# Attention and experts on one core: the chain behind each batch moves into the units of the next, maxima run 16 tiles ahead, and the experts get one stretch

## The chip, the cores and the metric

One core of one Trainium2 chip. The time is that of the core in device microseconds, as the median of several runs; lower is better. Times inside a run come from one profiled execution.

## What is computed

Input x has 16 batches of 512 tokens with 128 features. The kernel computes, in fp32,

```python
xn = _layernorm(x)
x = x + attention(xn) + experts(xn)

# attention: 16 heads of width 8
scores = jnp.einsum('bhqd,bhkd->bhqk', q, k) / scale
attn = jax.nn.softmax(scores, axis=-1)
out = jnp.einsum('bhqk,bhkd->bhqd', attn, v)
out = out.reshape(b, n, -1) @ Wo.T + bo

# experts: 8 of them, the two best of each token
gate_weights = jax.nn.softmax(x @ gate_w + gate_b, axis=-1)
topk_vals, topk_idx = jax.lax.top_k(gate_weights, 2)
h = gelu(x @ w1 + b1); h = gelu(h @ w2 + b2); expert_out = h @ w3 + b3
```

The 8192 tokens go twice each to one of 8 experts, by slots: 72 expert tiles of 256 slots.

## The kernel before

**Staging.** A run-up normalises all tokens, projects q, k and v of all batches and parks them in DRAM, computes the gates and the slots of the tokens (`route` on POOL, `place_experts` on VectorE, L1168 ff.), and computes the row maxima of batch 0. Then `body(b)` runs for b = 0 to 15 on every engine, each with its own program order.

**A batch.** q and k are split into three bf16 parts and stacked to 72 rows (`split` on POOL for batch b+3, then by DMA to DRAM and back as `qstack`, `kstack`, with the rows of quad q read as soon as quad q of the same buffer is used up). The softmax needs the row maximum of the scores ahead of the scores with keys on the partitions. So batch b does two streams: 64 maxima tiles of batch b+1 (a tile: one head, 128 queries; four matmuls side by side into one bank, then one `reduce_max` on VectorE, L1078), and 16 units of its own. A unit is a quad of 4 heads by 128 keys: scores in two halves into psS (four banks), an exp for each half on ScalarE (L789), and one unit later PV (`pv_unit`, L839), which accumulates into psV over 8 units. The maxima tiles go round three banks, psM 0, psM 1 and psX: tile i waits for the reduction of tile i-3 (`max_tiles`, L816). They are spread over 15 units, some 4.3 in each.

**Between two batches.** All engines walk the list `AUX` (L224): `max_turn` (maxima of b+1, split by VectorE, turned into psX, copied to mT, and by SyncE to DRAM and back into three more rows of `qstack`), `pv_last` (the PV of unit 15 and ScalarE's copy of psV), `out0` to `out3` (transposes of the result, divided by its denominators on VectorE, L1104 and L1108), `att_turn` (the attention rows turned, ScalarE's copy L719), `wo` (the output projection, L873) and its sum with x and bias on VectorE (L1115, `s_res`). The next batch's second half of scores, and its tiles behind the first, wait for parts of this.

**Experts.** Batches 5, 6 and 7 each have 24 expert tiles behind their units: `slot_turn`, `up`, `mid0`, `mid1`, `down`. The chain is spread between these tiles there. POOL scatters the tokens to slots during batches 0 to 4 (L582), gathers them again behind batch 7 (L612), and `combine(g)` weighs both rows of each token, adds them to the attention's result and leaves it for SyncE to store. `paced`, `scatter_unit`, `gather_unit` and `combine_unit` say in which unit. `combine(15)` stands behind the last batch.

**Queues.** SyncE alone issues the plain DMAs, in program order: it waits for each thing in turn (parked rows, `s_st` for used rows, `s_mT` for the maxima, `s_comb` for a store).

## Time and profile before

| | |
|---|---|
| median of 3 runs | 1232.46 us (1226.59 to 1245.22) |
| the profiled execution's own time | 1232.89 us |
| its span | 1231.1 us |
| TensorE busy | 1129.2 us (92%) |
| VectorE busy | 819.5 us (67%) |
| ScalarE busy | 708.1 us (58%) |
| POOL busy | 533.4 us (43%) |
| granted clock of TensorE, mean | 0.942 of full |

A row of a timeline has the start and the time of a group of instructions of one line, merged where they follow each other (x8: eight of them), and in brackets how long the engine was idle before it and what ended that. PE is TensorE, DVE is VectorE, ACT is ScalarE, SPq the queue of SyncE. A matmul is recorded somewhat longer than the distance to the next one. PEclk is the granted share of TensorE's clock over the stretch: 1.00 is 2.4 GHz, 0.50 is 1.2 GHz.

### The profile page before, as it was taken

The page shows a single profiled execution, that of the slowest core. Times are in us where ns is not written, and L with a number is a line of the kernel's source. Part 1 is how long each engine was busy: PE and PEld are TensorE (multiplying, and loading weights), DVE is VectorE, ACT ScalarE, POOL GpSimd, SP SyncE. Part 2 cuts the span into 40 slices and gives each one's busy share as a digit, 9 for nine tenths or more (in the row PEclk, how much of TensorE's full clock was granted, in tenths as well). Part 3 has the DMA queues.
Part 4 walks back from the last instruction along what each step waited for, and adds up shares of the span by engine and source line. Part 5 has one row for each costly group of instructions (what it writes and reads, how often), then busy time and mean ns, then how long its engine had stood idle before and what let it go on. Part 6 is the DMA issues. An engine that isn't in the chain of part 4 may idle for free.

```text
span 1231.1 us, 30289 instructions
## 1 busy us (share of the span) xinstructions
PE 1129.2 (92%) x12514; PEld 599.7 (49%) x12514; DVE 819.5 (67%) x1611; ACT 708.1 (58%) x932; POOL 533.4 (43%) x637
## 2 busy tenths in 40 slices
PE   4879889899898999999999999998989889898985
PEld 2433334333333469854888379853433334333422
DVE  7798879696787942277223932277969689686910
ACT  3524657575565754466445754475747567474764
POOL 3434768586766200030000200047857687844621
PEclk9997899898988999999999999999989899798987
DMA  4975364543536467755785568636355454633100
GB/s 158 306 254 165 110 194 117 169 154 115 177 101 199 140 197 233 229 164 149 224 227 159 173 196 233 206 104 184 93 170 165 110 160 127 175 83 80 45 21 9
DMA packets 134830, 193.11 MB, mean 157 GB/s; under 512 B 13718, under 2 KB 107766, under 8 KB 134646
## 3 DMA queue, kind: packets, MB, share of 16 engines
q1 hardware_dynamic: 125990, 173.35, 46.9%
...
## 4 chain that ended last, share of the span: by engine, by line
PE 84%; DVE 9%; ACT 3%; DMA 2%; issue 1%; POOL 1%; SPq 0%; POOLq 0%; DVEq 0%; ACTq 0%
PE psS L810 18%; PE psV L839 17%; PE psM L810 13%; PE psS L907 10%; PE psX L810 6%; PE psS L920 5%; PE psS L896 5%; DVE mx L1078 4%; PE psV L873 2%; PE psS L888 1%; DVE att L1108 1%; ACT probs L789 1%; PE psS L942 1%; PE psS L938 1%; PE psV L804 1%
## 5 line engine op out<-in xcount | busy, mean ns | idle before, releaser
L789 ACT ACTIVATE probs<-psS 128x1024 f32<-128x1024 f32 x512 | 497.4, 1021 | 226.6 <-PE psS L810 223.7
L1078 DVE TENSOR_REDUCE mx<-psM 128x1 f32<-128x512 f32 x688 | 448.9, 682 | 53.9 <-PE psM L810 43.8
L810 PE MATMUL psS<-qstack,kstack 75*32 75x512 bf16 x4096 | 329.9, 403 | 2.0 <-ACT probs L789 1.7
L839 PE MATMUL psV<-probs,v_s 128*32 128x512 f32 x2048 | 275.6, 615 | 0.6 <-ACT probs L789 0.6
L810 PE MATMUL psM<-kstack,qstack 72*32 72x512 bf16 x2752 | 267.8, 403 | 9.0 <-DVE mx L1078 9.0
L1078 DVE TENSOR_REDUCE mx<-psX 128x1 f32<-128x512 f32 x336 | 228.9, 681 | 11.3 <-PE psX L810 6.9
L612 POOL DMA_INDIRECT w_e<-slot_outs,slots x128 | 122.1, 954 | 218.7 <-ACT probs L789 188.4
L810 PEld LDWEIGHTS psS<-qstack,kstack 75*32 75x32 bf16 x4096 | 111.1, 101 | 124.2 <-issue 28.1
L810 PEld LDWEIGHTS psM<-kstack,qstack 72*32 72x32 bf16 x2752 | 75.2, 99 | 195.2 <-DVE mx L1078 122.5
L582 POOL DMA_INDIRECT slot_rows<-xn,slots x128 | 123.2, 962 | 63.4 <-ACT probs L789 33.7
L907 PE MATMUL psS<-h,w_e 128*128 128x256 f32 x576 | 147.6, 380 | 1.7 <-ACT h L724 1.7
L810 PE MATMUL psX<-kstack,qstack 72*32 72x512 bf16 x1344 | 137.1, 398 | 1.7 <-DVE mx L1078 1.7
L601 POOL TENSOR_TENSOR v_s<-v_f,bv_s 128x512 f32<-128x512 f32 x16 | 20.6, 1285 | 268.1 <-DMA v_f<-v_rows 267.8
L729 ACT ACTIVATE h<-psS,w_e 128x256 f32<-128x256 f32 x144 | 68.2, 473 | 111.7 <-PE psS L907 111.7
L1127 DVE TENSOR_TENSOR ys<-psS,w_e 128x256 f32<-128x256 f32 x72 | 30.5, 424 | 133.4 <-PE psS L920 133.4
L907 PEld LDWEIGHTS psS<-h,w_e 128*128 128x128 f32 x576 | 98.4, 190 | 10.7 <-ACT h L724 2.9
L839 PEld LDWEIGHTS psV<-probs,v_s 128*32 128x32 f32 x2048 | 62.2, 114 | 51.4 <-issue 4.1
L810 PEld LDWEIGHTS psX<-kstack,qstack 72*32 72x32 bf16 x1344 | 36.8, 99 | 83.5 <-DVE mx L1078 43.1
L724 ACT ACTIVATE h<-psS,w_e 128x256 f32<-128x256 f32 x144 | 60.3, 470 | 27.9 <-PE psS L896 27.9
L920 PE MATMUL psS<-w_e,h 128*128 128x128 f32 x576 | 75.9, 275 | 0.0
L920 PEld LDWEIGHTS psS<-w_e,h 128*128 128x128 f32 x576 | 74.2, 192 | 2.8
L896 PE MATMUL psS<-xT,w_e 128*128 128x256 f32 x288 | 73.9, 379 | 0.0
...
## 6 DMA issues: line engine op xcount, KB each, us to landing
...
```

Source lines behind the costliest of these rows:

```text
L582: pool.indirect_dma_start(out=xs_d, out_offset=bass.IndirectOffsetOnAxis(ap=slots[:, k, t:t + 1], axis=0), in_=xn[:, t, :], in_offset=None ...
L612: pool.indirect_dma_start(out=gathered[g % 2][:, CH * k + c, :], out_offset=None, in_=ys_d, in_offset=bass.IndirectOffsetOnAxis(ap=slots[: ...
L724: act.activation(h1[:, c, :], psS[:, 0, c * SLOT:(c + 1) * SLOT], ACT.Gelu, bias=w_e[t % WBUFS][:, BIAT + c:BIAT + c + 1]).then_inc(s_h1, 1)
L729: act.activation(h2[:, c, :], psS[:, MID_BANKS[c], 0:SLOT], ACT.Gelu, bias=w_e[t % WBUFS][:, BIAT + 2 + c:BIAT + 3 + c]).then_inc(s_h2, 1)
L789: act.activation(probs[:, u % CH, 2 * half:2 * half + 2, :], psS[:, 2 * half:2 * half + 2, :], ACT.Exp, scale=SCALE).then_inc(s_exp, 1)
L810: mm = pe.matmul(dst[32 * n:32 * (n + 1), :], lhsT[:, 32 * n:32 * (n + 1)], rhs, start=True, stop=True, tile_position=(0, 32 * n))
L839: mm = pe.matmul(psV[32 * j:32 * (j + 1), :], v_s[par][:, kc, at:at + 32], probs[:, u % CH, j, :], start=(kc == 0 and not second), stop=(k ...
L896: mm = pe.matmul(psS[:, 0, c * SLOT:(c + 1) * SLOT], w[:, c * P:(c + 1) * P], xT[t % 2][:, :], start=True, stop=True)
L907: mm = pe.matmul(psS[:, MID_BANKS[c], 0:SLOT], w[:, at:at + P], h1[:, k, :], start=(k == 0), stop=(k == 1))
L920: mm = pe.matmul(psS[:, 2, c * P:(c + 1) * P], h2[:, k, c * P:(c + 1) * P], w[:, at:at + D], start=(k == 0), stop=(k == 1))
L1078: dve.reduce_max(mx[:, c, col:col + 1], max_banks[(CH * h + c) % 3], AX.X).then_inc(s_mx, 1)
L1127: dve.tensor_tensor(ys[t % XBUFS][:, :, :], psS[:, 2, 0:2 * D].rearrange("p (c d) -> p c d", d=D), w[:, None, :].to_broadcast([P, 2, D]), ...
```

## The change

- The list between batches is gone. `chain(b, u)` puts the parts of batch b-1 behind units of batch b: `pv_last` in unit 0, `out0` and `out1` in unit 1, `out2` and `out3` in unit 2, `att_turn` in 3, `wo` in 4. They write to psX (`turned_out`, `out_bank`) instead of psV, psM and psX. Only behind batch 15 the old order stands (`LAST_CHAIN`).
- The maxima run ahead by `LEAD` = 16 tiles: batch b does tiles 16 to 63 of b+1 in units 0 to 11, four in each, turns those maxima in unit 12 and does tiles 0 to 15 of b+2 in units 12 to 15. The first 16 tiles of batch 1 come in the run-up, on TensorE between the last projections and the first scores, on VectorE ahead of `place_experts`.
- `max_bank`: for batches from 2 on, tiles 0 to 35 alternate between the two banks of psM, and tiles from 36 (unit 5) go round all three.
- All 72 expert tiles stand behind batch 5, with `pv_last` ahead of them and the rest of the chain in batch 6.
- `place_experts` is cut in three: `find_spares` comes in unit 6 of batch 1, `find_experts` in unit 6 of batch 2.
- SyncE writes and reads back the row of maxima at quad 2, ahead of the rows of that quad, and loads `xres` at quad 0 behind the sum of the batch before. The gathers have a pace of 9 units instead of 7, `combine(g)` comes in unit 6 of batch g+1 or later.
- For batch 15, `fold` adds the weighed expert rows to `xres` during the batch, and VectorE's last sum goes to the output buffer.

```diff
-MOE0, MOE1, PER = 5, 8, 24
+MOE0, MOE1, PER = 5, 6, 72
...
-        MAX_UNITS = 15
+        MAX_END = 12
...
-        AUX = ["max_turn", "pv_last", "out0", "out1", "out2", "out3", "att_turn", "wo"]
-        def between(b, moe):
...
-            steps = aux[0:2] + [("slot_turn", 0), ("slot_turn", 1), ("up", 0)]
-            aux = aux[2:]
+        CHAIN = {1: ("out0", "out1"), 2: ("out2", "out3"), 3: ("att_turn",), 4: ("wo",)}
+        LAST_CHAIN = ("pv_last", "out0", "out1", "out2", "out3", "att_turn", "wo")
+        def chain(b, u):
+            return CHAIN.get(u, ()) if b else ()
...
@@ -236,11 +237,35 @@
                 steps.append(("mid1", t))
                 if t + 1 < PER:
                     steps.append(("up", t + 1))
-                if t == 0 or len(aux) >= PER - t:
-                    steps.append(aux.pop(0))
                 steps.append(("down", t))
-            return steps + aux
+            return steps
+        def is_moe(b):
+            return MOE0 <= b < MOE1
+        LEAD = QUAD * CH
+        def max_stream(b, u):
+            if u < MAX_END:
+                g, lo, n, at, last = b + 1, LEAD, 4 * HEADS, u, MAX_END
+            else:
+                g, lo, n, at, last = b + 2, 0, LEAD, u - MAX_END, UNITS - MAX_END
+            first, end = (lo + (n - lo) * k // last for k in (at, at + 1))
+            return (g, first, end) if g < NB else (g, 0, 0)
+        FREE_X = LEAD + 5 * (4 * HEADS - LEAD) // MAX_END
+        def max_bank(g, i):
+            return i % 3 if g < 2 or i >= FREE_X else i % 2
+        def same_bank_free(g, i):
+            n = 4 * HEADS * g + i - 1
+            while n >= 0 and max_bank(n // (4 * HEADS), n % (4 * HEADS)) != max_bank(g, i):
+                n -= 1
+            return n + 1
         def pairs(v):
...
             return slice(first + q % 2, first + 2 * QUAD, 2)
-        def turned_out(c):
+        def turned_out(b, c):
+            if has_next(b):
+                return psX[:, 2 * P * (c % 2):2 * P * (c % 2 + 1)]
             return (psV[:, :], psM[:, 1, :], psM[:, 0, :], psX[:, :])[c]
...
-        PACE = 7
...
         def combine_unit(g):
-            at = max(gather_unit(g) + 7, UNITS * (g + 1) + 1)
-            return at if at % UNITS < 12 else at - at % UNITS + UNITS
+            at = max(gather_unit(g) + 7, UNITS * (g + 1) + 6)
...
                     sp.dma_start(v_f[:, :], v_d[b + 1]).then_inc(s_v_in, 16)
-                sp.wait_ge(s_res, AHEAD + b)
-                sp.dma_start(xres[:, :, :].rearrange("p c d -> p (c d)"),
...
+                    for g in stored(b, q) if has_next(b) else ():
+                        store_out(g)
+                    if b + 2 < NB:
                         sp.wait_ge(s_st, 2 * UNITS * b + 2 * CH * (q + 1))
+                    if q == 2 and has_next(b):
+                        write_max(b + 1, 1 - par)
+                        read_max(b + 1, 1 - par)
+                    if b + 2 < NB:
                         read_rows(par, q)
-                        if q == 2 and has_qk(b):
-                            write_rows(b + 3, i + (par + 3) // 2, 1 - par)
-                elif has_next(b):
-                    for q in range(HEADS // QUAD):
-                        for g in stored(b, q):
-                            store_out(g)
-                    write_max(b + 1, 1 - par)
-                    read_max(b + 1, 1 - par)
+                    if q == 0:
+                        sp.wait_ge(s_res, AHEAD + b)
+                        sp.dma_start(xres[:, :, :].rearrange("p c d -> p (c d)"),
+                                     x_v[bass.ds(b, 1)].rearrange("b p k -> (b p) k")).then_inc(s_xres, 16)
+                    if q == 2 and has_qk(b):
+                        write_rows(b + 3, i + (par + 3) // 2, 1 - par)
                 for t in range(PER if moe else 0):
...
             def store_out(g):
-                sp.wait_ge(s_comb, g + 1)
+                if has_next(g):
+                    sp.wait_ge(s_comb, g + 1)
...
             def add_bias(b):
                 pool.wait_ge(s_xres, 16 * (b + 1))
-                pool.tensor_tensor(xres[:, :, :], xres[:, :, :], bo_s[:, None, :].to_broadcast([P, CH, D]),
-                                   ALU.add).then_inc(s_xb, 1)
+                ins = pool.tensor_tensor(xres[:, :, :], xres[:, :, :], bo_s[:, None, :].to_broadcast([P, CH, D]),
+                                         ALU.add)
+                if has_next(b):
+                    ins.then_inc(s_xb, 1)
+                else:
+                    ins.then_inc(s_half, 1)
+                    fold(b)
+            def fold(g):
+                pool.wait_ge(s_gath[g % 2], 16 * 2 * CH * (g // 2 + 1))
+                for k in range(2):
+                    rows = gathered[g % 2][:, CH * k:CH * (k + 1), :]
+                    for c in range(CH):
+                        t = CH * g + c
+                        pool.tensor_scalar(rows[:, c, :], rows[:, c, :], (gate1, gate2)[k][:, t:t + 1], 0.0,
+                                           ALU.mult, ALU.add).then_inc(s_weigh, 1)
+                    pool.wait_ge(s_weigh, CH * (2 * g + k + 1))
+                    pool.wait_ge(s_half, g + 1 + k)
+                    pool.tensor_tensor(xres[:, :, :], xres[:, :, :], rows, ALU.add) \
+                        .then_inc((s_half, s_xb)[k], 1)
...
             batches(body)
-            combine(NB - 1)
...
                         act.wait_ge(s_st, 2 * UNITS * b + 2 * u + half + 1)
-                        if u >= CH and half == 0:
+                        if UNITS * b + u >= CH and half == 0:
                             act.wait_ge(s_pvu, UNITS * b + u - CH + 1)
                         act.activation(probs[:, u % CH, 2 * half:2 * half + 2, :],
                                        psS[:, 2 * half:2 * half + 2, :], ACT.Exp, scale=SCALE).then_inc(s_exp, 1)
+                    if u == 0 and b and not is_moe(b - 1):
+                        step("pv_last", None, b - 1)
+                    for kind in chain(b, u):
+                        step(kind, None, b - 1)
                     if u == UNITS // 2:
                         act.wait_ge(s_pvu, UNITS * b + u)
+                        if b:
+                            act.wait_ge(s_wo, b)
                         act.activation(ot[:, 0, :], psV[:, :], ACT.Copy).then_inc(s_ot, 1)
-                for kind, t in between(b, moe):
+                for kind, t in moe_steps() if moe else ():
                     step(kind, t, b)
             batches(body)
+            for kind in LAST_CHAIN:
+                step(kind, None, NB - 1)
...
-            def max_tiles(g, pair, par, first, last):
+            def max_tiles(g, first, last):
                 for i in range(first, last):
                     q, c = i // (QUAD * CH), i % CH
-                    h = head(q, i // CH % QUAD)
+                    h, par = head(q, i // CH % QUAD), g % 2
                     if i % (QUAD * CH) == 0:
-                        pe.wait_ge(s_stack[par][q], 32 * (pair + 1))
-                    if i >= 3:
-                        pe.wait_ge(s_mx, 4 * HEADS * g + i - 2)
-                    quarters(max_banks[i % 3], qstack[par][0:STACK, h, c * P:(c + 1) * P],
+                        pe.wait_ge(s_stack[par][q], 32 * (g // 2 + 1))
+                    if same_bank_free(g, i):
+                        pe.wait_ge(s_mx, same_bank_free(g, i))
+                    if g >= 2 and max_bank(g, i) == 2 and i < FREE_X + 3:
+                        pe.wait_ge(s_res, AHEAD + g - 1)
+                    quarters(max_banks[max_bank(g, i)], qstack[par][0:STACK, h, c * P:(c + 1) * P],
                              kstack[par][0:STACK, h, :]).then_inc(s_mxmm, 1)
...
                         pe.wait_ge(s_ot, 2 * b + 2)
-                    elif c == 1 and has_next(b):
-                        pe.wait_ge(s_mx, 4 * HEADS * (b + 2))
-                    elif c == 3 and has_next(b):
-                        pe.wait_ge(s_mT, b + 2)
-                    dst = turned_out(c)
+                    if has_next(b):
+                        if c == 0:
+                            pe.wait_ge(s_mT, b + 2)
+                        elif c == 2:
+                            pe.wait_ge(s_norm, CH * b + 2)
+                    elif c == 3:
+                        pe.wait_ge(s_res, AHEAD + b)
+                    dst = turned_out(b, c)
                     for q in range(HEADS // QUAD // 2):
                         mm = pe.transpose(dst[:, q * P:(q + 1) * P], ot[:, q, c * P:(c + 1) * P], ident_s[:, :])
                     mm.then_inc(s_outt, 1)
                 elif kind == "att_turn":
                     pe.wait_ge(s_norm, CH * (b + 1))
-                    turn_rows(psV[:, :], att, s_att)
+                    turn_rows(out_bank(b), att, s_att)
...
-                max_tiles(0, 0, 0, n, n + 1)
+                max_tiles(0, n, n + 1)
                 while done < (n + 1) * len(BESIDE_MAX) // (4 * HEADS):
                     run_up(*next(beside))
                     done += 1
...
             pe.wait_ge(s_kf, NB)
...
             pe.wait_ge(s_mT, 1)
...
             def body(b, i, par, moe):
                 pe.wait_ge(s_mrow, 16 * (b + 1))
-                tiles = [min(4 * HEADS, 4 * HEADS * u // MAX_UNITS) for u in range(UNITS + 1)]
                 for u in range(UNITS):
                     q, kc = u // CH, u % CH
-                    cuts = [min(tiles[u] + n, tiles[u + 1]) for n in range(3)] + [tiles[u + 1]]
+                    g, first, last = max_stream(b, u)
+                    cuts = [min(first + n, last) for n in range(3)] + [last]
                     for half in range(2):
-                        if u == 0 and half == 1:
-                            if moe:
-                                pe.wait_ge(s_y, AHEAD + PER * (b - MOE0))
-                            elif b >= MOE1:
-                                pe.wait_ge(s_y, AHEAD + ETILES)
-                        if u:
+                        if u == 0 and half == 1 and MOE0 < b <= MOE1:
+                            pe.wait_ge(s_y, AHEAD + PER * (b - MOE0))
+                        if b or u:
                             pe.wait_ge(s_exp, 2 * UNITS * b + 2 * u + half - 1)
                         for j in range(2 * half, 2 * half + 2):
                             h = head(q, j)
                             mm = quarters(psS[:, j, :], kstack[par][0:SROWS, h, kc * P:(kc + 1) * P],
                                           qstack[par][0:SROWS, h, :])
                         mm.then_inc(s_st, 1)
-                        if u == 0 and half == 0 and b:
-                            pe.wait_ge(s_norm, CH * b)
-                        if has_next(b):
-                            max_tiles(b + 1, i + (par + 1) // 2, 1 - par, cuts[half], cuts[half + 1])
+                        max_tiles(g, cuts[half], cuts[half + 1])
                     if u:
                         pv_unit(b, par, u - 1)
-                    if has_next(b):
-                        max_tiles(b + 1, i + (par + 1) // 2, 1 - par, cuts[2], cuts[3])
-                for kind, t in between(b, moe):
+                    elif b and not is_moe(b - 1):
+                        pv_unit(b - 1, 1 - par, UNITS - 1)
+                    max_tiles(g, cuts[2], cuts[3])
+                    for kind in chain(b, u):
+                        step(kind, None, b - 1, 1 - par)
+                    if u == MAX_END and has_next(b):
+                        step("max_turn", None, b, par)
+                for kind, t in moe_steps() if moe else ():
                     step(kind, t, b, par, moe)
             batches(body)
+            for kind in LAST_CHAIN:
+                step(kind, None, NB - 1, (NB - 1) % 2)
...
-                    src = turned_out(c)[:, 0:2 * P].rearrange("p (h e) -> p h e", e=SECOND)
-                    dve.wait_ge(s_outt, CH * b + c + 1)
+                    src = turned_out(b, c)[:, 0:2 * P].rearrange("p (h e) -> p h e", e=SECOND)
+                    dve.wait_ge(s_outt, CH * b + (c // 2 * 2 + 2 if has_next(b) else c + 1))
...
+                    total = xn[:, CH * b:CH * (b + 1), :]
+                    if not has_next(b):
+                        dve.wait_ge(s_out[b % 2], 16 * (b // 2))
+                        total = outbuf[b % 2]
+                    dve.tensor_tensor(total, out_bank(b).rearrange("p (c d) -> p c d", d=D),
                                       xres[:, :, :], ALU.add).then_inc(s_res, 1)
...
+            def find_spares():
+                count = sums[:, 1, 0:NE]
...
+            def find_experts():
...
             step("max_turn", None, -1, 1)
+            max_tiles(1, 0, LEAD)
             place_experts()
             def body(b, i, par, moe):
                 for u in range(UNITS):
-                    if has_next(b):
-                        max_unit(b + 1, u)
-                if has_next(b):
-                    split_max(b + 1)
-                for kind, t in between(b, moe):
+                    if u == MAX_END and has_next(b):
+                        split_max(b + 1)
+                    max_tiles(*max_stream(b, u))
+                    for kind in chain(b, u):
+                        step(kind, None, b - 1, 1 - par)
+                    if u == MAX_END and has_next(b):
+                        step("max_turn", None, b, par)
+                    if (b, u) == (1, 6):
+                        find_spares()
+                    if (b, u) == (2, 6):
+                        find_experts()
+                for kind, t in moe_steps() if moe else ():
                     step(kind, t, b, par, moe)
             batches(body)
+            for kind in LAST_CHAIN:
+                step(kind, None, NB - 1, (NB - 1) % 2)
```

## Rows read from the trace of the kernel before

**Rows 1.** The page, the chain that ended last: share of the span by engine

```profile
PE 84%; DVE 9%; ACT 3%; DMA 2%; issue 1%; POOL 1%; SPq 0%; POOLq 0%; DVEq 0%; ACTq 0%
```

**Rows 2.** Between first scores: stretch, its us, busy PE, PEld, DVE, ACT, POOL, PEclk

```profile
121.47:178.61 57.14, 49.10 (x666) 20.50 (x666) 47.66 (x86) 33.36 (x36) 44.20 (x49) 0.93 0.49 150
178.61:229.43 50.82, 47.02 (x665) 19.87 (x664) 43.22 (x78) 32.84 (x35) 37.87 (x40) 0.97 0.50 152
229.43:283.82 54.39, 50.33 (x665) 20.33 (x665) 43.84 (x78) 32.95 (x35) 37.30 (x39) 0.91 0.49 149
...
392.67:534.11 141.44, 139.19 (x1193) 100.16 (x1192) 64.54 (x126) 78.14 (x133) 9.62 (x10) 0.97 0.63 187
...
670.92:807.54 136.62, 134.54 (x1194) 98.73 (x1193) 63.90 (x126) 77.94 (x134) 9.62 (x10) 1.00 0.65 194
```

**Rows 3.** Timeline of TensorE in batch 2 (start, us, engine, line, operation)

```profile
247.58 1.03 PE L839 MATMUL psV<-probs,v_s 128*32 128x512 f32 x8
248.44 0.39 PE L810 MATMUL psX<-kstack,qstack 72*32 72x512 bf16 x4
...
250.17 1.03 PE L839 MATMUL psV<-probs,v_s 128*32 128x512 f32 x8
```

**Rows 4.** Timeline of TensorE between batches 2 and 3, idle time in brackets

```profile
276.21 0.38 PE L852 MATMUL psX<-ident_b,mparts 128*48 128x128 bf16 x4 [1.17 <-DVE mparts L1091]
...
278.31 0.44 PE L865 MATMUL psV<-ident_s,ot 128*128 128x128 f32 x2 [0.72 <-ACT ot L716]
...
280.88 0.66 PE L804 MATMUL psV<-ident_s,att 128*128 128x128 f32 x4 [1.48 <-DVE att L1108]
282.23 1.66 PE L873 MATMUL psV<-wo_s,ot 128*128 128x128 f32 x8 [0.69 <-ACT ot L719]
```

**Rows 5.** Timelines of VectorE and TensorE: reductions, a freed bank, the split of maxima

```profile
85.49 1.28 DVE L1078 TENSOR_REDUCE mx<-psM 128x1 f32<-128x512 f32 x2
...
86.83 0.40 PE L810 MATMUL psM<-kstack,qstack 72*32 72x512 bf16 x4 [0.20 <-DVE mx L1078]
...
274.86 0.22 DVE L1084 TENSOR_SCALAR mparts<-mx 128x64 bf16<-128x64 f32 x1
...
276.63 0.42 DVE L1098 COPY mT<-psX 48x512 bf16<-48x512 bf16 x1 [0.57 <-PE psX L852]
```

**Rows 6.** By tile max_rows: who waited for it (us, times)

```profile
  PE psS L810: 0.4, 1
```

**Rows 7.** Timelines of VectorE (place_experts) and TensorE behind the run-up

```profile
112.27 1.06 DVE L1171 TENSOR_REDUCE xT<-w_e 128x8 f32<-128x512 f32 x1
...
120.19 1.25 DVE L1191 TENSOR_TENSOR xT<-spare_j,xT 128x128 f32<-128x128 f32 x1
...
126.41 1.28 DVE L1078 TENSOR_REDUCE mx<-psM 128x1 f32<-128x512 f32 x2
...
127.15 0.62 PE L810 MATMUL psM<-kstack,qstack 72*32 72x512 bf16 x4 [3.98 <-DVE mx L1078]
```

**Rows 8.** Timeline of TensorE in the experts: `down` of two tiles

```profile
628.49 1.05 PE L920 MATMUL psS<-w_e,h 128*128 128x128 f32 x8
...
632.20 1.05 PE L920 MATMUL psS<-w_e,h 128*128 128x128 f32 x8
```

**Rows 9.** Timeline of ScalarE in batch 15

```profile
1207.96 3.77 ACT L789 ACTIVATE probs<-psS 128x1024 f32<-128x1024 f32 x4 [0.18 <-PE psS L810]
1211.92 1.94 ACT L789 ACTIVATE probs<-psS 128x1024 f32<-128x1024 f32 x2 [0.18 <-PE psS L810]
```

**Rows 10.** Timeline of the end: the last sum and the last store

```profile
1222.18 0.69 DVE L1115 TENSOR_TENSOR xn<-psV,xres 128x512 f32<-128x512 f32 x1 [3.96 <-PE psV L873]
...
1228.59 0.34 SPq L486 DMA_DIRECT2D out<-w_e  x1
```

**Rows 11.** Busy time in two stretches of the run-up (columns as in rows 2)

```profile
81.00:88.00 7.00, 4.68 (x39) 2.14 (x40) 6.63 (x12) 1.28 (x2) 3.79 (x3) 1.00 0.60 220
88.00:100.00 12.00, 12.00 (x54) 3.93 (x54) 8.71 (x14) 1.97 (x3) 1.27 (x1) 0.51 0.49 137
```

47 lines of the change are left out of this document (25 added, 22 removed).

## The prediction

> **What bounds the kernel now.** I read the chain that ended last first: TensorE holds 84% of it, VectorE 9% [rows 1]. Then the busy time between the first scores of one batch and of the next [rows 2]. A plain batch takes 50.82 us where TensorE's granted clock averages 0.97 and 54.39 where it averages 0.91; the only difference is how long the clock stays at 1.2 instead of 2.4 GHz, so a dip costs up to 3.6 us. Third, the timeline of TensorE inside a batch [rows 3]: a unit with four maxima tiles takes 2.60 us (247.58 to 250.17): PV 0.86, and 1.74 left for eight pieces of one shape, four maxima tiles and the scores of four heads, so 0.217 each. TensorE has no pause there, so the inside of a batch is bound by its instructions: 16 x (0.87 + 0.86) + 64 x 0.217 = 41.6 us. Fourth, the timeline between two batches [rows 4]: from the turned maxima at 276.21 to the next scores at 283.82, with waits of 1.17, 0.72, 1.48 and 0.69 us. Beside some 3.0 us of real work (turned maxima 0.35, transposes 1.1, att_turn 0.55, wo 0.9; the last PV belongs to the 41.6), some 6 us per boundary are latency of ScalarE and VectorE, and behind them the clock has fallen.
>
> **What the change removes.** The chain of batch b (PV, out0 to out3, att_turn, wo) goes into units 0 to 4 of batch b+1, and the turned maxima into unit 12; no boundary without work is left, except around the experts and at the end. Without waits a batch would take 41.6 + 3.0 = 44.6 us. The pause that carries the clock down goes too; the longest new stretch with waits, unit 12, still computes for more than half of its time (below).
>
> **What it adds: waits for a bank.** psX is now the chain's, so the tiles of units 12 to 15 and 0 to 4 have two banks, not three. VectorE takes a tile each 0.60 us (two in 1.28, one being 0.68), and TensorE starts on the freed bank 0.06 us behind the end (86.77 to 86.83); with a tile's 0.40 us and 0.05 us to the next reduction, a bank turns round in 1.19 us [rows 5]. Stepping a four-tile unit (scores, tile, scores, tile, PV, tile, tile) with these: the first tile after 0.43 us of scores finds its bank in use until 0.75, a wait of 0.31; the others find theirs free. So 2.91 us instead of 2.60 in such a unit. Units 1 and 2 end on VectorE with two normalisations each, about 0.5 us apiece (four in the 2.1 us between the transposes and att_turn [rows 4]); that makes the third and fourth tiles of unit 2 wait 0.65 in all. Stepped so, units 1 to 4 wait 1.3 together, unit 0 0.3. In unit 12 VectorE first ends tile 63 (whose bank tile 0 wants: 0.9), then splits the maxima, 1.2 us from 274.86 [rows 5]: 0.55 more, so 1.5; units 13 to 15 0.7. Together 3.8 us, and a batch 44.6 + 3.8 = 48.4. Bounds: nothing (44.6) to a VectorE that is late by each insertion in full: four normalisations 2.0, the split 1.2, the copy of the maxima 0.4, the sum 0.7 and nine times 0.31, 7.1 (51.7). I keep 3.8, because the tiles of one unit need only 2.4 of VectorE's time and it catches up.
>
> ScalarE gets three copies of 0.6 us into units in which it works 1.94 of 2.6; hidden. If it weren't, they would cost 1.8 a batch. The DMA pair for the row of maxima starts from the copy in unit 12, some 7.6 us ahead of the first scores; before it had 6.8 (277.05 to 283.82) and TensorE waited once, 0.4 us [rows 6]. Hidden. SyncE issues it ahead of the rows of quad 2, which aren't read until unit 4. The load of xres now waits for the sum of b-1, at the end of unit 4, and add_bias wants it in unit 8, some 8 us on; if it were late, it would hold up POOL alone. POOL is busy for 37 to 44 us a batch in the stretch with scatters [rows 2], more with the pauses of issue; at 48.4 it is nearly full, but its results (v, split rows, bias) are wanted 12 units or more after they are due. Hidden, at nothing, unless it falls more than some 30 us behind.
>
> **The run-up gets worse.** VectorE did place_experts from 112.27 to 126.41, 9.2 us of it under TensorE's last projections; TensorE then waited 3.98 us at 127.15 [rows 7]. Now VectorE has to reduce 16 tiles first, which TensorE issues only behind the projections, at 121.5. They run at VectorE's pace: tile 15 goes out near 130.0 (121.5 + 0.45 + 12 x 0.60 + 0.74). Only then come scores (+8.5), and VectorE goes on to place_experts, now without its two last parts: 7.9 us (112.27 to 120.19), from 131.5 to 139.4. TensorE has three banks to fill and stops at tile 19 until 140.1. The two parts taken out (6.2 us together, 120.19 to 126.41) stand in unit 6 of batches 1 and 2, where the filled banks cover some: 5.5 us are left. In batch 0 there remain 41.6 less 0.87, 0.65 and the last PV of 0.86, or 39.2, waits of unit 12 on 2.2 with the turned maxima's 0.35 (2.5), and, since TensorE stood for 8 us, a clock dip: 3.6. Batch 1 starts at 140.1 + 39.2 + 2.5 + 3.6 = 185.4, 6.8 later than before. POOL's slot numbers wait for the same part of place_experts; the scatters start later by about as much, yet have until batch 5 ends. Bounds: no dip and half the two parts covered (-6), or a clock that is low from the 16 tiles on and a dip twice as long (+4).
>
> **Experts.** A tile costs 3.71 us (628.49 to 632.20 [rows 8]), TensorE without pause. A batch with 24 took 136.62 [rows 2]; less 24 x 3.71, 41.6 and 3.0 that leaves 3.0 for the entry, 1.2 of it the split. One stretch of 72 is 266.8 and some 2 for its one entry. With three plain batches, 3 x 48.4 + 268.8 = 414.0, where before the three took 414.9 (392.67 to 807.54 [rows 2]): two entries fewer, but before, the tiles already covered the chain. Nothing gained.
>
> **The end.** Batch 14 has no tiles in its last four units: 48.4 less 3.5, 0.35 and 2.2, plus 0.9 since ScalarE then leads: 43.2. Batch 15 is ScalarE's: four exps and their pause 3.77 + 0.18 for two units [rows 9], 31.6, three copies 1.8, waits 0.5; with the first scores 34.4. Then as before 9.0 us to the end of the last sum (1213.86 to 1222.87), and the store right behind it. The combine on POOL between 1222.87 and 1228.59, 5.7 us, leaves the path: fold does it from unit 8, with some 16 us left in the batch, behind the combine of batch 14 from unit 6. From the store's issue to the end 2.5 [rows 10].
>
> **Sum.** 185.4 + 4 x 48.4 + 5.5 = 384.5; + 414.0 = 798.5; + 6 x 48.4 + 43.2 = 1132.1; + 34.4 + 9.0 + 0.1 + 2.5 = 1178.1 us of span, 1231.1 before. The profiled run's own time was 1.8 above its span, 1232.89, and the median is 1232.46: so 1180 us, 4.3% less.
>
> **Rivals.** *The clock dips all the same.* Between 81 and 88 us TensorE was busy 67%, with small waits for VectorE, and behind that ran at 0.51 of the clock [rows 11]. Unit 12 now holds 2.6 us of work in 4.1. If a dip follows it each batch, 3.0 to 3.6 us come back 14 times: about 1225, no change. Against it: the waits are short and the next units full. The Trainium skill (TensorE: Matmul & The Clock Gate, A second HAM failure mode: psum-queue depth-cycling) tells of this, a kernel whose small pauses between bank turns made the clock swing; by that rule this rival would be the forecast. The trace agrees in the run-up, and differs inside the batches.
>
> *TensorE and VectorE hold each other up more than stepped*, the upper bound of 51.7: 3.3 x 14 = 46 on top, 1226, no change. VectorE's 43 to 44 us a batch against 48.4 speak for some of it.
>
> *Slower: SyncE is blocked.* It serves stores and waits for POOL's combine in the same order as the row of maxima. If combine is more than 2.6 us late at unit 12, each batch from 6 on, and POOL's backlog delays the split rows in batches 0 to 4, the first scores wait. It decides from 5.9 us of wait at each of 13 boundaries (77 us, 1257); at 8 us it is 1284. POOL is free for a quarter or more of each batch before, which speaks against.
>
> *Better: the waits vanish*, 44.6 a batch: 1180 - 14 x 3.8 = 1127.
>
> **Chances.** Forecast (46.5 to 50 a batch, 1153 to 1203) 0.62; better than that 0.08; dips 0.12; held up 0.11; slower 0.07. The range, 1148 to 1222, takes in the forecast and most of the cases in which dips or hold-ups come in part of the batches, some 0.8 in all. Faster by over 2% (below 1208; 2% is about what a measurement of this kernel can tell) has 0.62 + 0.08 and 0.08 from such partial cases, 0.78; same 0.16; slower 0.06.
>
> **What would show it.** Distances between the first scores of two batches near 48.4, granted clock 1.00 in them; TensorE waits of 0.3 in units 12 to 4 and 1.5 in unit 12, none in 5 to 11; first scores at 130, a wait of 8 us behind them; 72 expert tiles at 3.71; the last store right behind the last sum. It is wrong if batches take over 51 us, if the clock is below 0.97 in them, or if the first scores of a batch wait for the DMA of the maxima.

## The result

| | kernel before | changed kernel |
|---|---|---|
| median, us | 1229.91 (4 runs, 1226.59 to 1245.22) | 1195.60 (4 runs, 1187.44 to 1199.80) |
| ratio, 95% interval | | 0.9722 (0.9648 to 0.9795) |
| span of the profiled run, us | 1231.1 | 1185.5 |

The change makes the kernel 2.8% faster; 1180 was forecast, 15.6 us less than it took. In two later groups of runs, on two different chips, it took 1193.89 and 1195.30 (ratios below). A median here is over all executions, while a ratio leaves out those over 1.5% above the fastest of their kernel, so it need not be the quotient of two medians. Two gaps make up the 15.6: 7.4 us lie inside the profiled execution (1185.5 against 1178.1), and the other 8.2 between that execution, the fastest of the four, and the median.

The page of the changed kernel: busy time, granted clock in 40 slices, and the chain that ended last.

```profile
PE 1104.3 (93%) x12513; PEld 594.1 (50%) x12514; DVE 826.8 (70%) x1611; ACT 706.7 (60%) x928; POOL 534.0 (45%) x637
...
PEclk9997799999999999999999999999999999999999
...
PE 77%; DVE 16%; ACT 2%; issue 2%; DMA 1%; SPq 1%; POOL 0%
```

Against [rows 1] VectorE's share of the chain has nearly doubled, and ScalarE's is down: the latencies between the batches are gone, and what TensorE still waits for is a reduction. Behind the run-up no slice shows a low clock; the one dip there (a dip is a stretch at half clock, 0.50), in batch 2, is too short for a slice to show. By stretch, between first scores, as in [rows 2]:

```profile
130.29:183.01 52.72, 46.54 (x641) 21.32 (x637) 47.26 (x86) 31.96 (x33) 39.22 (x44) 0.88 0.27 74
183.01:232.07 49.06, 46.90 (x668) 19.27 (x664) 44.72 (x82) 33.09 (x35) 36.29 (x39) 1.00 0.53 157
232.07:285.85 53.78, 48.58 (x668) 19.78 (x664) 47.74 (x84) 33.20 (x35) 42.74 (x45) 0.97 0.48 148
285.85:334.42 48.57, 46.72 (x668) 19.27 (x664) 44.22 (x78) 33.09 (x35) 31.33 (x34) 1.00 0.54 157
334.42:384.55 50.13, 46.90 (x668) 19.25 (x664) 45.72 (x78) 33.09 (x35) 39.99 (x42) 1.00 0.54 161
384.55:705.02 320.47, 315.66 (x2260) 259.79 (x2253) 105.93 (x223) 164.63 (x326) 14.66 (x16) 1.00 0.75 221
...
1045.98:1094.40 48.42, 46.70 (x668) 19.67 (x664) 43.92 (x78) 33.09 (x35) 24.78 (x34) 1.00 0.48 136
1094.40:1139.33 44.93, 43.11 (x604) 18.40 (x596) 35.25 (x64) 32.57 (x35) 23.12 (x28) 1.00 0.22 59
```

A plain batch takes 48.4 to 48.9 us at a clock of 1.00, where before it took 50.82 at 0.97 or 54.39 at 0.91 [rows 2]. All stages, from the first scores in the traces:

| stage, us | before | forecast | profiled run | a second run |
|---|---|---|---|---|
| to the first scores | 121.5 | 130.0 | 130.3 | 137.7 |
| batch 0 | 57.1 | 55.4 | 52.7 | 52.7 |
| batches 1 to 4 | 214.1 | 199.1 | 201.5 | 200.3 |
| batch 5 and the experts | 141.4 | 317.2 | 320.5 | 320.3 |
| batches 6 to 13 | 590.4 | 387.2 | 389.4 | 390.4 |
| batch 14 | 53.9 | 43.2 | 44.9 | 44.6 |
| batch 15 to the end | 52.7 | 46.0 | 46.2 | 45.6 |
| span | 1231.1 | 1178.1 | 1185.5 | 1191.5 |

(Before, 48 of the 72 expert tiles lie in batches 6 and 7.) "A second run" is the profiled one of the unchanged file in a later group (`after_same_chip`): what sets it apart is the run-up, 7.4 us.

### The profile page after: what moved, and what is told of

Read it like the earlier page. It is cut to its first block, busy times and chain, and to the rows that moved or that the text cites. A ratio compares the mean times of both kernels' runs of the same rounds, so it can differ in the third digit from the quotient of the medians.

```text
span 1185.5 us, 30419 instructions
## 1 busy us (share of the span) xinstructions
PE 1104.3 (93%) x12513; PEld 594.1 (50%) x12514; DVE 826.8 (70%) x1611; ACT 706.7 (60%) x928; POOL 534.0 (45%) x637
## 4 chain that ended last, share of the span: by engine, by line
PE 77%; DVE 16%; ACT 2%; issue 2%; DMA 1%; SPq 1%; POOL 0%
PE psV L899 16%; PE psS L866 14%; PE psM L866 14%; DVE mx L1143 12%; PE psS L971 10%; PE psS L984 5%; PE psS L960 5%; PE psX L866 3%; PE psX L937 1%; PE psS L1002 1%; PE psS L1006 1%; PE psS L952 1%; ACT probs L837 1%; PE psV L1013 1%; PE psX L929 1%
## 5 line engine op out<-in xcount | busy, mean ns | idle before, releaser
L1143 DVE TENSOR_REDUCE mx<-psM 128x1 f32<-128x512 f32 x856 | 552.9, 684 | 72.8 <-PE psM L866 60.9
L866 PE MATMUL psM<-kstack,qstack 72*32 72x512 bf16 x3424 | 320.0, 386 | 38.8 <-DVE mx L1143 33.0
L866 PE MATMUL psS<-qstack,kstack 75*32 75x512 bf16 x4096 | 314.5, 382 | 2.2 <-ACT probs L837 1.8
L899 PE MATMUL psV<-probs,v_s 128*32 128x512 f32 x2048 | 267.8, 596 | 0.6 <-ACT probs L837 0.6
L866 PEld LDWEIGHTS psM<-kstack,qstack 72*32 72x32 bf16 x3424 | 93.1, 95 | 286.3 <-DVE mx L1143 198.3
L866 PEld LDWEIGHTS psS<-qstack,kstack 75*32 75x32 bf16 x4096 | 106.1, 97 | 102.1 <-ACT probs L837 14.7
L1143 DVE TENSOR_REDUCE mx<-psX 128x1 f32<-128x512 f32 x168 | 114.7, 683 | 11.0 <-PE psX L866 7.6
L866 PE MATMUL psX<-kstack,qstack 72*32 72x512 bf16 x672 | 69.5, 394 | 6.0 <-DVE mx L1143 6.0
L657 POOL TENSOR_SCALAR w_e<-w_e,gate 128x128 f32<-128x128 f32 x120 | 42.6, 374 | 64.0 <-ACT probs L837 63.8
L1190 DVE COPY xT<-psS 128x256 f32<-128x256 f32 x72 | 30.6, 425 | 50.5 <-PE psS L952 50.4
```

The source lines that it names most:

```text
L657: pool.tensor_scalar(rows[:, c, :], rows[:, c, :], (gate1, gate2)[k][:, t:t + 1], 0.0, ALU.mult, ALU.add).then_inc(s_weigh, 1)
L866: mm = pe.matmul(dst[32 * n:32 * (n + 1), :], lhsT[:, 32 * n:32 * (n + 1)], rhs, start=True, stop=True, tile_position=(0, 32 * n))
L899: mm = pe.matmul(psV[32 * j:32 * (j + 1), :], v_s[par][:, kc, at:at + 32], probs[:, u % CH, j, :], start=(kc == 0 and not second), stop=(k ...
L1143: dve.reduce_max(mx[:, i % CH, col:col + 1], max_banks[max_bank(g, i)], AX.X).then_inc(s_mx, 1)
```

## Where the time is won and lost inside a batch

Unit 12 of batch 3 in the changed kernel, the timeline of TensorE:

```profile
321.59 0.61 PE L866 MATMUL psS<-qstack,kstack 75*32 75x512 bf16 x8
323.03 0.40 PE L866 MATMUL psM<-kstack,qstack 72*32 72x512 bf16 x4 [0.83 <-DVE mx L1143]
...
324.76 0.93 PE L866 MATMUL psM<-kstack,qstack 72*32 72x512 bf16 x8
325.62 0.40 PE L914 MATMUL psX<-ident_b,mparts 128*48 128x128 bf16 x4
325.95 0.40 PE L866 MATMUL psS<-qstack,kstack 75*32 75x512 bf16 x4
```

One visible wait, then the turned maxima without a pause. From first scores to first scores the units of a plain batch measured 3.01, 3.62, 3.75, 3.37, 3.80, seven of 2.60, 4.20, 2.61, 2.93, 2.93 us. Over instructions (2.60 a unit, 3.0 for the chain and the turned maxima) that is 0.4 of waiting in unit 0, 1.5 in units 1 to 4, 1.3 in unit 12 and 0.7 in 13 to 15: 3.9 in all against the 3.8 of the stepping.

In two or three batches of each profile of the changed kernel unit 12 took 5.9 (in the edited ones, where the split itself stayed as it is, in none to four). VectorE, POOL and TensorE in batch 12:

```profile
1032.53 0.94 POOL L641 DMA_INDIRECT w_e<-slot_outs,slots  x1 [0.30 <-issue]
1032.92 1.93 DVE L1149 TENSOR_SCALAR mparts<-mx 128x64 bf16<-128x64 f32 x1
...
1033.49 1.29 POOL L668 TENSOR_TENSOR xres<-xres,bo_s 128x512 f32<-128x512 f32 x1
...
1034.88 0.22 DVE L1151 SCALAR_TENSOR_TENSOR mr<-mx,mparts 128x64 f32<-128x64 f32 x1
...
1036.25 0.40 PE L866 MATMUL psM<-kstack,qstack 72*32 72x512 bf16 x4 [1.31 <-DVE mx L1143]
```

The first operation of the split, 0.20 us elsewhere, lasts 1.93 and ends 0.06 behind POOL's addition to xres. In batches 0 and 4 it is the same (1.89 and 1.90), and it need not be the same operation: any of the four that falls into the addition, or up to 0.7 us ahead of it, ends 0.05 to 0.10 behind it. In batches 8 and 9 the operation began 0.7 into the addition and lasted 0.62; unit 12 took 4.65 there, which is why plain batches range from 48.4 to 48.9. `bias_first` below tests this. The Trainium skill (SBUF — State Buffer, Who interferes with whom) describes a port pair that VectorE and GpSimd (POOL) share under an exclusive lock: the one that issues first has it for its whole instruction, and the other is fully blocked. The trace agrees as to the end of the wait. It differs in the order: the VectorE operation is recorded as starting 0.57 us ahead of the addition and still ends behind it. That the lock is the cause is likely, not shown; the runs show only that the addition is.

## Experiments

Twelve kernels ran, ten edited ones and the changed kernel twice, in three groups on three chips. The kernel before had medians of 1230.58, 1239.60 and 1230.94 in them, so a run is compared with others of its group, or by stages of its profile. Behind each median stands the ratio to the kernel before of the same group, with its 95% interval. The first group (kernel before 1230.58) holds the first four.

**Unchanged.** The changed kernel again.

> The changed kernel once more, unaltered, to see what sets its own spread of 1187 to 1200 us. Theory: the slower executions are those in which TensorE's clock falls to half behind a stall in some batches; the spans of the four runs so far go with the mean granted clock (1185.5 us at 0.982, 1191.9 at 0.978, 1197.9 at 0.968, 1195.5 at 0.966). Then a profile with a clock under 0.98 shows the same waits as before in every unit (about 3.0, 3.6, 3.75, 3.4, 3.8 us in units 0 to 4, 4.2 to 4.7 in unit 12), and the extra time sits in units behind a stall, at half clock. Rival: the extra time is wait for a DMA or for POOL at full clock; then some unit is long with the clock at 1.00.

1193.89 us, 0.9727 (0.9643 to 0.9811). Its profiled run had a mean clock of 0.981 and took 1188.3 us, 2.8 more than that of the result, and most of its units were the same. Batch 1 took 50.85 and had a unit 12 of 5.97 at a clock of 1.00, as the rival has it (the section above has the cause). Batches 2 and 12 took 54.84 and 51.75, with dips behind a stall, as the theory has it.

**The kernel before with one stretch of 72 expert tiles.**

```diff
-MOE0, MOE1, PER = 5, 8, 24
+MOE0, MOE1, PER = 5, 6, 72
-        PACE = 7
+        PACE = 9
```

> The kernel before with one part of the change alone: all 72 expert tiles behind batch 5 (and gathers and combines paced for that). Theory: the chain of two batches loses its cover by expert tiles and becomes two boundaries of 9 us, with a clock dip behind some; two entries are saved. Batches 5 to 7 were 414.9 us; they become 41.5 + 266.8 + 6.3 for the batch with the experts and 50.8 to 54.4 each for two plain ones, 416 to 423. So 1 to 8 us slower than before, about 1236. Rival: the one long stretch is itself a gain (fewer entries, table loads and waits), 6 us faster or more; then a part of the gain of the whole change came from it.

1242.54 us, 1.0108 (1.0016 to 1.0200); batches 5 to 7 took 318.81 + 50.15 + 53.90 = 422.9, before 414.9. In the old order the long stretch alone loses: two more boundaries stand without tiles.

**The 16 tiles beside the last projections.**

```diff
-            for kind, g in BEHIND_MAX:
+            for k, (kind, g) in enumerate(BEHIND_MAX):
                 run_up(kind, g)
+                if k == 0: pe.wait_ge(s_mT, 1)
+                max_tiles(1, LEAD * k // n, LEAD * (k + 1) // n)   # n = len(BEHIND_MAX)
-            max_tiles(1, 0, LEAD)
```

> The changed kernel with the first 16 tiles of batch 1 laid between the nine last projections instead of behind them. Theory: what the run-up lost was the order (VectorE idle for 9.6 us ahead of the tiles, then tiles at VectorE's pace of 0.60 us with nothing else on TensorE). The first scores come at 125 instead of 130.3, VectorE's place_experts ends near 130 instead of 136.3, and batch 1 starts 6 us earlier; the rest stays, so 6 us faster, 4 to 9. Rival: the wait for place_experts behind the first scores just grows by what the start gains, since VectorE is the bound there; then under 2 us. Second rival: place_experts gets POOL beside it again and takes 7.9 us, not 4.8: then 3 us less of the gain.

1192.83 us, 0.9684 (0.9592 to 0.9776), 1 us from the unchanged one. Missed. Timeline of TensorE:

```profile
119.16 0.59 PE L914 MATMUL psX<-ident_b,mparts 128*48 128x128 bf16 x4 [1.16 <-DVE mparts L1159]
119.68 2.08 PE L1002 MATMUL psS<-probs,wq_s 128*128 128x512 f32 x2
...
127.41 1.13 PE L1002 MATMUL psS<-probs,wq_s 128*128 128x512 f32 x2
...
136.76 0.60 PE L866 MATMUL psS<-qstack,kstack 75*32 75x512 bf16 x8
...
143.52 0.62 PE L866 MATMUL psM<-kstack,qstack 72*32 72x512 bf16 x4 [5.01 <-DVE mx L1146]
```

The first scores come 17.6 us behind the turned maxima, in the changed kernel 18.8: 1.2 won, where 5 was expected. The first projections take 2.08 us and the later ones 1.13: up to 126.4 us this stretch ran at half the clock. In `best` below, where it ran so for only 3.4 us, the same order takes 15.9, 2.9 less than the changed kernel's 18.8. The wait for place_experts behind the scores is longer, 5.01 instead of 3.60, but costs nothing against the changed kernel: the tile that waits goes out 6.8 us behind the first scores in both (143.52 less 136.76, and 137.09 less 130.29).

**A third bank for tiles 4 to 19.**

```diff
+            if g >= 2 and X_FROM <= i < X_TO:      # 4, 20
+                return (i + 1) % 3
+                    if g >= 2 and i == X_FROM:
+                        pe.wait_ge(s_mT, g)
             # out0 waits for the reduction of tile 19 of batch b+2
```

> The changed kernel with psX as a third bank for tiles 4 to 19 (units 13 to 15 and 0), in which the chain does not need it. Theory: the 0.3 us by which units 14, 15 (2.93) and 0 (3.01) are longer than a three-bank unit (2.60) is the wait for one of only two banks. They become 2.60 and 2.65, unit 13 stays, so 1.0 us for each of 14 batches, 14 us faster. Rival: VectorE as a whole sets that pace (it is behind after the split of the maxima), and the waits only move: units 14 to 0 get shorter, units 1 and 2 longer by as much, and the total changes by under 4 us.

1187.35 us, 0.9660 (0.9571 to 0.9749). Units 14, 15 and 0 fell to 2.60, as expected; unit 13 rose from 2.61 to 3.34. Tile 4 takes psX, where the turned maxima stand until VectorE has copied them. A batch: 47.90, 0.5 won instead of 1.0. In batch 4 a unit 12 of 5.52 was followed by a dip of 10.2 us, and that batch took 53.81.

**The second group** (another chip, kernel before 1239.60): the third bank from tile 8, which leaves unit 13 alone.

```diff
-        X_FROM, X_TO = 4, 20
-                return (i + 1) % 3
+        X_FROM, X_TO = 8, 20
+                return i % 3
```

> The changed kernel with three banks for the maxima tiles 8 to 19 (units 14, 15 and 0) while tiles 0 to 7 keep two. In the profile with tiles 4 to 19 on three banks units 14, 15 and 0 fell from about 3.0 to 2.60 us, but unit 13 rose from 2.61 to 3.34 since tile 4 waited for the copy of the turned maxima. If that wait was the whole loss, unit 13 is back at 2.61 and a batch takes 48.43 - 0.33 - 0.33 - 0.41 = 47.4 us, 1.06 less than the changed kernel, about 14 us over the kernel (1178 to 1184). Rival: units 1 and 2 hand the gain back (3.0 -> 3.5 there), since VectorE's two normalisations and four tiles set their end: then 47.9 a batch, -7 us, 1187, as with tiles 4 to 19.

1181.87 us, 0.9574 (0.9495 to 0.9653). Stretches between first scores:

```profile
983.67:1031.18 47.51, 46.24 (x668) 20.25 (x664) 43.92 (x78) 32.73 (x36) 31.93 (x42) 1.00 0.54 157
1031.18:1078.58 47.40, 46.22 (x668) 20.48 (x664) 43.66 (x78) 32.73 (x36) 24.80 (x34) 1.00 0.47 139
```

47.40 against 48.43, and unit 13 at 2.61: 1.03 a batch, as expected. So the missing bank cost what the stepping had for it (three waits of 0.3), and units 1 and 2 did not hand it back. The group has no run of the changed kernel; the 48.43 is that of the result's profile.

**find_spares and find_experts back in the run-up.**

```diff
             place_experts()
+            find_spares()
+            find_experts()
-                    if (b, u) == (1, 6): find_spares()
-                    if (b, u) == (2, 6): find_experts()
```

> The changed kernel with find_spares and find_experts put back behind place_experts in the run-up (undoing that part of the change). Theory: what the cut saved ahead of batch 0 is nearly all given back in units 7 and 8 of batches 1 and 2. The run-up's wait of TensorE at tile 19 grows from 3.6 to about 9 us (1.5 for find_spares, 3.6 to 4 for find_experts, undisturbed by POOL), batch 1 falls by about 0.6 and batch 2 by 3.7 to 6 (its units 7 and 8 took 6.26 and 4.28, 2.60 is plain), so the total moves by -1 to +3 us: no difference that can be measured. Rival (the cut is worth its full length because the filled banks cover it in unit 6): +5 to +6 us. Rival (the longer pause also brings a longer dip of the clock in batch 0): +3 to +6 more.

1190.99 us, 0.9629 (0.9541 to 0.9717). Timeline of TensorE in the run-up:

```profile
140.80 0.64 PE L866 MATMUL psM<-kstack,qstack 72*32 72x512 bf16 x4
150.07 0.62 PE L866 MATMUL psM<-kstack,qstack 72*32 72x512 bf16 x4 [8.62 <-DVE mx L1143]
```

The wait rose from 3.60 to 8.62, batch 0 from 52.72 to 58.64; batches 1 and 2 fell from 49.06 and 53.78 to 48.73 and 49.00. That is 0.8 us more in all, with a longer dip in batch 0 in it (27 us at half clock from the last tiles on, instead of 17), and without POOL's addition in unit 12 of batch 0, which took 4.22 instead of 5.91. What the cut saves comes back, as expected.

**No fold**: the combine of batch 15 behind its last sum, as before.

```diff
-                    ins.then_inc(s_half, 1)
-                    fold(b)
             batches(body)
+            combine(NB - 1)
```

> The changed kernel with the combine of batch 15 done by POOL behind its last sum, as before (undoing the fold). Theory: the combine of 5.7 us is back on the path: the tail from the first scores of batch 15 to the end goes from 45.3-46.2 to 51-52 us, all else the same, total +5.7 (5 to 6.5). Rival: fold itself slows unit 8 to 15 of batch 15 by sharing with VectorE, so that undoing it costs only 3 or less.

1196.69 us, 0.9685 (0.9610 to 0.9761). Timeline of its end, and then of the changed kernel's:

```profile
1186.16 0.69 DVE L1175 TENSOR_TENSOR xn<-psV,xres 128x512 f32<-128x512 f32 x1 [3.91 <-PE psV L931]
1187.04 1.41 POOL L654 TENSOR_SCALAR w_e<-w_e,gate 128x128 f32<-128x128 f32 x4 [22.26 <-DVE xn L1175]
...
1192.56 0.34 SPq L512 DMA_DIRECT2D out<-w_e  x1
```

```profile
1182.34 0.69 DVE L1185 TENSOR_TENSOR w_e<-psV,xres 128x512 f32<-128x512 f32 x1 [3.51 <-PE psV L937]
1183.06 0.34 SPq L515 DMA_DIRECT2D out<-w_e  x1
```

6.40 us from the sum to the store, against 0.72: 5.7, as expected. The tail (batch 15 to the end) was 52.29, against 46.21, and the median lies 5.7 above that of the kernel with place_experts whole, on the same chip.

**A longer pause in unit 12**: the last two operations of the split three times.

```diff
+                for k in range(4):
+                    dve.wait_ge(s_mp, 8 * g + 4 + k)
+                    # k even: tensor_copy(part[1], mr); odd: part[2] = mr - part[1]
```

> The changed kernel with the last two operations of the split of the maxima done three times, so that unit 12 waits longer: four more small VectorE operations of 0.2 to 0.3 us each in every batch from 0 to 14, at the place where TensorE waits. Theory (TensorE bound, the clock stands such a pause): unit 12 goes from 4.3-4.6 to 5.3-5.8 us, nothing else changes, +0.9 to 1.2 per batch, +13 to +18 in all. Rival (the clock falls behind a longer pause): a dip of 3.0 to 3.6 us follows unit 12 in most batches, +55 to +65 in all. Rival (VectorE has slack there): +0 to 4.

1220.67 us, 0.9861 (0.9794 to 0.9927). Stretches of batches 3, 4 and 12:

```profile
302.82:358.38 55.56, 51.59 (x669) 20.76 (x664) 46.89 (x82) 33.16 (x35) 36.88 (x39) 0.91 0.55 172
358.38:407.85 49.47, 46.96 (x668) 20.00 (x664) 44.87 (x82) 33.09 (x35) 36.45 (x38) 1.00 0.45 126
...
1028.57:1082.36 53.79, 49.85 (x668) 20.27 (x664) 46.62 (x82) 33.20 (x35) 31.80 (x42) 0.94 0.52 155
```

From the first scores to the end it took 1082.1 us, the changed kernel 1055.2: 26.9 more. About 15 are the pause itself (unit 12 at 5.2 instead of 4.2 in a batch like 4), and most of the rest is dips: in 5 of 15 batches (0, 3, 9, 10, 12) the clock went to half at the end of unit 12 or behind it. These five had units 12 of 5.6 to 7.3 us, and in three of them (0, 3, 12: 6.9 to 7.3) POOL's addition had met the split as well. The eight batches in which unit 12 grew by the one us alone, to 5.2 to 5.4, had no dip behind it, and neither had batch 6 with 5.7. Both theories hold in part: the rival of the dips has its place, but one us more brought it only where unit 12 was long already.

**The third group** (kernel before 1230.94) begins with the changed kernel.

> The changed kernel, nothing edited, beside the others of this group. All theories: 0.973 of the kernel before (0.965 to 0.980), with unit 12 at about 5.9 us in two or three of the batches in which POOL's addition to xres falls on the split of the maxima.

1195.30 us, 0.9780 (0.9717 to 0.9843).

**POOL's addition earlier.**

```diff
-                    if u == UNITS // 2:
-                        add_bias(b)
+                    if u == 6:
+                        add_bias(b)      # ahead of split(b + 3)
```

> The changed kernel with POOL's addition to xres (1.28 us) due in unit 6, ahead of the split of rows, instead of unit 8, so that it no longer reaches unit 12, where VectorE splits the maxima with four operations of 0.2 us. Theory (an operation of VectorE that runs into that addition lasts until it ends): no unit 12 above 4.8 us, where the changed kernel had two or three at 5.9 in each profile; 1.2 to 1.7 us less in each of these, 3 to 5 us in all, a little more with a dip of the clock that no longer follows. Rival (the long operation has another cause, such as the indirect transfers that POOL issues there all the time): two or three units 12 at 5.9 as before, and no gain.

1187.15 us, 0.9711 (0.9644 to 0.9778). No unit 12 above 4.45. But the addition now met find_spares in batch 1 (VectorE and POOL):

```profile
213.35 0.28 DVE L1264 TENSOR_TENSOR xT<-spare_j,xT 128x128 f32<-128x128 f32 x1
213.67 2.04 DVE L1266 TENSOR_TENSOR xT<-xT 128x128 f32<-128x128 f32 x1
```

```profile
214.28 1.27 POOL L668 TENSOR_TENSOR xres<-xres,bo_s 128x512 f32<-128x512 f32 x1
```

2.04 us instead of some 0.3, and its end again behind that of the addition: where the addition goes, the long operation goes. Unit 7 of that batch took 4.98 instead of 3.27. From the first scores to the end the profiles give 1049.9 against 1053.8, 3.9 us less, as expected; the medians are 8 apart, more than that, and the run-up varies by as much (last part of the next section).

**Three stretches of 24 tiles in the changed kernel.**

```diff
-MOE0, MOE1, PER = 5, 6, 72
+MOE0, MOE1, PER = 5, 8, 24
-        PACE = 9
+        PACE = 7
```

> The changed kernel with its expert tiles in three stretches of 24 behind batches 5, 6 and 7 (and the pace of the gathers that goes with them) instead of one of 72 behind batch 5: undoing that part of the change alone. In the profile of the changed kernel the last unit of batch 5 with the experts took 274.87 us; less 72 tiles of 3.71 and a unit of 2.9 an entry costs 4.8. Theory: two more entries cost 9.6, since the chain of a batch no longer lies beside the tiles; with what the tiles still cover, +6 to +10 us. Rival (the prediction's own terms, 2 per entry): +4. Rival (nothing gained by one stretch): 0, within 2.

1206.42 us, 0.9870 (0.9780 to 0.9960), 11 more than the changed kernel beside it.

```profile
391.30:533.50 142.20, 137.74 (x1205) 100.08 (x1198) 65.20 (x127) 78.78 (x134) 14.07 (x15) 1.00 0.68 207
533.50:675.03 141.53, 136.90 (x1193) 99.78 (x1193) 64.30 (x126) 78.38 (x134) 9.63 (x10) 1.00 0.63 188
675.03:816.29 141.26, 136.90 (x1193) 99.76 (x1193) 64.30 (x126) 78.39 (x134) 9.64 (x10) 1.00 0.62 188
```

425.0 for batches 5 to 7 against 416.5: 8.5 for two entries and exits, within the 6 to 10 expected. The three last units took 96.66, 96.83 and 96.56; less 24 tiles of 3.71 (89.0) and a unit of 2.93 an entry costs 4.7.

**Four edits together**: the third bank from tile 8, the tiles beside the projections, the addition in unit 6, and find_experts cut into four parts.

```diff
-                    if (b, u) == (2, 6):
-                        find_experts()
+                    if b in (2, 3) and u in (6, 9):
+                        find_experts((b - 2) * (ETILES // 2), (u - 6) // 3)
```

> Four edits to the changed kernel together: three banks for the maxima tiles 8 to 19; the first 16 maxima tiles of batch 1 interleaved with the last nine projections of the run-up; POOL's addition to xres due in unit 6; find_experts cut into four parts in units 6 and 9 of batches 2 and 3. Theory: 1.03 us less in each of 14 batches (14), 1.2 in the run-up, 3 to 5 from unit 12, and batch 2 at a plain length, where its units 7 and 8 cost 5 with a dip of the clock: 22 to 25 us less than the changed kernel on the same chip, 0.953 to 0.957 of the kernel before. Rival (freed waits come back as other waits of VectorE, which works 44 us of 47.4): 15 or less.

1163.91 us (six runs, 1161.98 to 1169.85), 0.9524 (0.9463 to 0.9585): 31.4 less than the changed kernel beside it, where 22 to 25 was expected. Batches 2, 4 and 12:

```profile
227.93:276.08 48.15, 46.45 (x669) 19.58 (x665) 44.85 (x81) 32.72 (x35) 37.66 (x41) 1.00 0.54 160
323.92:371.36 47.44, 46.25 (x668) 20.54 (x664) 43.74 (x78) 32.73 (x35) 37.53 (x40) 1.00 0.56 167
977.37:1024.78 47.41, 46.22 (x669) 20.45 (x665) 43.69 (x78) 32.73 (x35) 31.87 (x42) 1.00 0.51 153
```

From the first scores to the end 1032.0 against 1053.8: 21.8, just below what was expected for the batches; batch 2 went from 53.40 to 48.15. The other 8 us are the run-up (first scores at 129.8 instead of 137.7). Of these 4.9 lie ahead of the turned maxima (at 113.9 instead of 118.8), where it was at half clock for 27 us and not 48. The other 3.1 lie between them and the first scores (15.9 instead of 19.0), where the tiles now stand beside the projections. All six of its runs had a mean clock of 0.977 or more, the changed kernel 0.966 to 0.974; which edit does that, or whether chance did, no run tells.

## Why the prediction was right, and where not

*The mechanism and the rivals*: right for a plain batch. A batch of 44.6 us of instructions and 3.8 of waits was forecast, 48.4 to 48.9 measured; the clock is 1.00 in plain batches; the slower rival and the one of mutual hold-up (51.7) did not come, nor did the waits vanish (44.6). `third_bank2` priced the bank, `long_split` how near the dips are. One sign that the prediction names for being wrong did come, at one place. The first scores of batch 15 waited for the DMA of the maxima:

```profile
1139.33 1.05 PE L866 MATMUL psS<-qstack,kstack 75*32 75x512 bf16 x16 [0.42 <-DMA qstack<-max_rows]
```

Ten of the twelve profiles of the new order have this wait, of 0.2 to 1.1 us. Batch 14 has no tiles in its last four units, so these scores come 6.3 us behind the start of the copy of the maxima (1133.05), not the 7.6 of the prediction.

*The waits of unit 12*: 1.5 was forecast, 1.3 measured, but 3.0 where POOL's addition meets the split. This the prediction had not at all; it costs the profiled run 5 us, and now and then a dip (in the second run batch 12: 51.51).

*place_experts, 7.9 us*: the failed step of the run-up. It took 4.8:

```profile
131.55 1.07 DVE L1241 TENSOR_REDUCE xT<-w_e 128x8 f32<-128x512 f32 x1
...
133.27 0.17 DVE L1246 COPY xT<-xT 128x16 f32<-128x16 f32 x1
...
135.12 1.19 DVE L1259 TENSOR_TENSOR xT<-xT 128x8 f32<-128x8 f32 x1
```

```profile
135.03 1.26 POOL L595 TENSOR_TENSOR h<-h,xT 128x512 f32<-128x512 f32 x1 [13.69 <-DVE xT L1255]
```

The 7.9 was read from rows in which POOL computed beside it (the whole of place_experts ran so [rows 7]); the copy that takes 0.17 here took 1.10 there:

```profile
114.73 1.10 DVE L1176 COPY xT<-xT 128x16 f32<-128x16 f32 x1
```

Now POOL has run out of work 13.69 us before and waits for VectorE. Only the last small operation, which meets POOL's first, is long, 1.19 instead of 0.17. So TensorE waited 3.60, not 8, and batch 1 began at 183.0, not 185.4.

*The two parts in units 6, 5.5 us left*: near in the sum, with some luck, since a dip is in it that the forecast did not have: 0.6 and 5.3 above a plain batch (49.06 and 53.78 against 48.43). In batch 2 VectorE's 4.2 us, stretched by POOL's split of rows beside it (1.42 and 1.31 for operations that took 0.44 and 0.64 before), left TensorE waiting and then at half the clock for 3.4 us:

```profile
256.04 1.42 DVE L1275 TENSOR_TENSOR stats<-iota_s,xT 128x288 f32<-128x288 f32 x1
...
260.86 0.40 PE L866 MATMUL psX<-kstack,qstack 72*32 72x512 bf16 x4 [3.48 <-DVE mx L1143]
```

*The experts*: the entry was put at 2 and cost 4.7 (`after_moe24`); batch 5 and the tiles took 3.3 more than forecast. The old kernel ran parts of the chain between its first tiles; taking that work off in full, as the forecast did, gives the price of an entry whose gaps were filled, where the new one has them open. That is argued from the order of the work, not tested. One stretch did win against three in the new order, 8.5 us, and against the old kernel nothing was gained, as forecast (416.7 after, 414.9 before). In two runs (`third_bank2`, `no_fold`) a dip at the entry made it some 2.5 us longer still.

*The end*: 46.0 forecast, 46.2 measured; the fold is worth its 5.7. Batch 14 took 1.7 more than forecast. The forecast took the turned maxima (0.35) and all waits (2.2) out of it, but batch 14 still turns the maxima of batch 15: TensorE waited 0.52 for their split, and then the 0.42 above for their row.

*The profiled run for the median*: this step failed with 8.2 us, as much as all the others together (7.4, and those partly cancel: batch 0 took 2.7 less than forecast, the rest 10 more). The sum was set against one execution whose run-up was of the lucky kind. The same stretch of the run-up in the profiled run, and in the second run:

```profile
75.00:88.00 13.00, 8.97 (x75) 3.23 (x72) 12.57 (x22) 2.66 (x4) 5.36 (x5) 1.00 0.75 223
88.00:111.00 23.00, 20.91 (x123) 7.73 (x124) 17.70 (x30) 6.58 (x11) 2.75 (x3) 0.70 0.46 148
```

```profile
75.00:88.00 13.00, 13.00 (x62) 4.39 (x62) 12.46 (x20) 1.97 (x3) 5.54 (x5) 0.50 0.77 225
88.00:111.00 23.00, 22.78 (x107) 7.84 (x110) 13.22 (x22) 4.12 (x7) 1.27 (x1) 0.50 0.41 120
```

With the same instructions on the same code the clock fell at 75 us and stayed at half for 48, where in the other it fell at 88 for 14. Of the profiles here five had 14 us of it (first scores, in those of the new order, at 130.1 to 130.3), three 27 (at 129.8 to 132.6), and six 48 to 51 (at 136.8 to 142.0). The long one costs some 7.5 us, and the old kernel's profile, from which 1178 was summed, had the short one. It begins at 75 us, where the two kernels still run alike (TensorE is busy for 8.98 and 8.97 us from 75 to 88 in the profiles of the result). Yet both profiles of the old order had the short one, so no trace shows that the old kernel has the long one too. That it makes up the 8.2 us is argued as well: of the three slower executions only the mean clocks are known, 0.978, 0.968 and 0.966, and the second run above, with its long stretch, had 0.968.
